# The last normalisation of an attention and mixture-of-experts layer moved into the expert loop

## Chip, core and metric

One core of a Trainium2 chip runs the whole program. The metric is device time in microseconds (us), median of three runs. The engines are TensorE (PE; PEld is its weight load), VectorE (DVE), ScalarE (ACT), GpSimd (POOL) and SyncE (SP). Each has its own queue and works it off in order; they wait for each other on semaphores.

## The reference, cut to what matters

Only the end of the layer is touched. `x` holds N = 8192 rows of C = 256 numbers; E = 8 experts, two per row, at most CAP = 1024 rows per expert, given out in the order of the rows.

```python
x = _layernorm(x + attention(x))
logits = relu(x @ rw1 + rb1) @ rw2 + rb2
vals, ids = top_k(logits, 2);  probs = softmax(vals)
pos = cumsum(one_hot(ids_f, E), axis=0) - 1          # place in the expert
keep = pos_tok < CAP
disp = zeros((E, CAP, C)).at[ids_f, pos_c].add(xr * keep)
h  = relu(einsum('enc,ech->enh', disp, ew1) + eb1)
eo = einsum('enh,ehc->enc', h, ew2) + eb2
y  = (eo[ids_f, pos_c] * probs * keep).reshape(B, T, 2, C).sum(axis=2)
out = _layernorm(x + y)          # (x - mean) / sqrt(var + 1e-5)
```

A row that found no place in either of its experts is only normalised; the others get one or two contributions first.

## The kernel before, in words

`program` runs five stages: `project_heads`, `attend`, `mix_and_route`, `experts`, `normalize`. Each is a block: all engines meet at its end before the next begins.

`mix_and_route` normalises the rows for the first time, stores them in DRAM as `z` (`z_rows` in the profile) and scatters each row with three tags behind it (its number `ROW_ID`, its first choice `FIRST`, the logit gap `GAP`) into `disp` (`dispatched`). That scatter is an indirect DMA of POOL (line 1366): 128 rows a call, without adding, with a bounds check.

`experts` goes over 16 halves of an expert (`HALVES`; half q belongs to expert q // 2), each 512 rows in TT = 4 tiles of 128. For a half, PE runs `first(q)` (eight groups of six matmuls into the four banks `hid_ps`, line 1802), `turn(q + 1)` (transposes of the next rows, 1788) and `second(q)` (96 matmuls, 1819). ACT writes each hidden group twice (`hid_high`, 1860, and `hid`, a ring of two, 1863); DVE subtracts the two (`hid_low`, 1933) and signals `hid_done`. From its fifth group on, `first(q)` waits for the `hid_low` of four groups earlier. At the end of a half DVE's `add_bias(q)` adds the bias (`eo_sum`, 1914) and multiplies by the row's share (`eo`, 1922). POOL then adds the four tiles to `z` with four indirect DMAs that accumulate (1769). DVE also reads the tags of each half (`read_tags`) and turns them into shares (`weights_of`). SP loads rows (1748, a ring of four) and the experts' weights. The weights are split into a high and a low part once per expert (ACT 1837 and 1840, DVE 1880).

`normalize` then loads all of `z` in 16 chunks of 512 rows (SP, 1990), and for each chunk DVE takes statistics of four tiles (2021, 2024), ACT the root (2001), DVE the factor and the shift (2028, 2030), ACT scales three tiles (2006) and POOL the fourth (1984); SP stores the chunk (1994).

The two loops of POOL and of DVE that the change rewrites:

```python
            for q in range(HALVES):            # POOL
                pool.wait_ge(eo_weighed, TT * (q + 1))
...
            for q in range(HALVES):            # DVE
                read_tags(q)
```

Of the kernel before, what the change touches and what calls it, by code (L numbers as in the profile page):

```python
# [42 lines left out]
TAGS = 3  # L43
ROW = C + TAGS
ROW_ID, FIRST, GAP = C, C + 1, C + 2
# [19 lines left out]
class Carried:  # L65
# [4 lines left out]
    def __init__(self, nc, ctx):  # L70
# [11 lines left out]
        self.rw1_in = s.sem("rw1_in")  # L82
# [725 lines left out]
def attend(nc, a, d, kept, first):  # L808
# [10 lines left out]
    with ExitStack() as ctx:  # L819
# [53 lines left out]
        def _(sp):  # L873
# [31 lines left out]
            def first_rows():  # L905

                for i in range(2):
                    sp.wait_ge(y_out[i], 16 * G * NC // 2)
                load_sums(sp, d, slice(0, EARLY), kept.sums[:], kept.sums_in[0])
                load_values(sp, d, 0, kept.yk, kept.rows_in[0])  # L910
                sp.dma_start(kept.xr[:], x_src[0]).then_inc(kept.rows_in[0], 16)
                sp.dma_start(kept.rw1[:], a["rw1"].rearrange("(k p) n -> p k n", p=P)).then_inc(kept.rw1_in, 16)
# [139 lines left out]
        def _(pool):  # L1052
# [5 lines left out]
            nc.gpsimd.tensor_copy(empty_rows[:, :, ROW_ID].bitcast(U32), empty_ids[:]).then_inc(empty_set, 1)  # L1058
# [90 lines left out]
def mix_and_route(nc, a, d, kept, early):  # L1149
# [8 lines left out]
    with ExitStack() as ctx:  # L1158
# [20 lines left out]
        row_ids = sb("row_ids", [P, B * NC, TT])  # L1179
# [295 lines left out]
        def _(act):  # L1475
# [33 lines left out]
            ready(act, kept.rw1_in, 16)  # L1509
# [9 lines left out]
        def _(dve):  # L1519
# [86 lines left out]
            def place(c, n):  # L1606
# [18 lines left out]
                v.tensor_copy(tags[:, :, ROW_ID].bitcast(U32), row_ids[:, ci])  # L1625
# [62 lines left out]
def experts(nc, a, d, early):  # L1688


    HALVES = 2 * E
    RING = 4
    with ExitStack() as ctx:
# [4 lines left out]
        rows = sb("rows", [P, RING, TT, ROW])  # L1698
        row_ids = sb("row_ids", [P, RING, TT], U32)
        is_first = sb("is_first", [P, RING, TT])  # L1700
        other = sb("other", [P, RING, TT])
        ratio = sb("ratio", [P, RING, TT])
        total = sb("total", [P, RING, TT])
        share = sb("share", [P, RING, TT])
# [10 lines left out]
        eo = sb("eo", [P, 2, TT, C])  # L1715
        xt_ps = [ps(f"xt{i}", [P, CH]) for i in range(KC)]
# [3 lines left out]
        rows_in = [sem(f"rows_in{i}") for i in range(RING)]  # L1720
        turned = sem("turned")
# [10 lines left out]
        expert_added = sem("expert_added")  # L1732
        share_step = sem("share_step")
        other_done = sem("other_done")
        ratio_done = sem("ratio_done")
        share_done = sem("share_done")
        added = [sem(f"added{i}") for i in range(2)]
        block = ctx.enter_context(nc.Block())

        rows_src = d["disp"].rearrange("(h t p) c -> h p t c", p=P, t=TT)  # L1740

        @block.sync
        def _(sp):
            def load_rows(q):
                if q >= RING:
                    sp.wait_ge(turned, KC * (q - RING + 1))
                    sp.wait_ge(other_done, q - RING + 1)
                sp.dma_start(rows[:, q % RING], rows_src[q]).then_inc(rows_in[q % RING], 16)

            for q in range(RING):  # L1750
                load_rows(q)
            for q in range(HALVES):
# [4 lines left out]
                if q + RING < HALVES:  # L1757
                    load_rows(q + RING)
                if q % 2 and e < E:
                    sp.wait_ge(eo_done, 2 * (q + 1))  # L1760
                    early.load_biases(sp, e, e % SUBS)

        @block.gpsimd
        def _(pool):
            for q in range(HALVES):
                pool.wait_ge(eo_weighed, TT * (q + 1))
                pool.sem_inc(early.due, 1)
                for t in range(TT):
                    pool.indirect_dma_start(  # L1769
                        d["z"], bass.IndirectOffsetOnAxis(ap=row_ids[:, q % RING, t:t + 1], axis=0),  # L1770
                        eo[:, q % 2, t, :], None, compute_op=ALU.add,
                    ).then_inc(added[q % 2], 16)
                if q % 2:
                    for i in range(2):
                        pool.wait_ge(added[i], 16 * TT * (q // 2 + 1))
                    pool.sem_inc(expert_added, 1)
# [54 lines left out]
        def _(act):  # L1831
# [16 lines left out]

            high_w1(0)
            rows_of(0)  # L1850
            high_w2(0)
            for q in range(HALVES):
# [12 lines left out]
                act.wait_ge(other_done, q + 1)  # L1865
                nc.scalar.activation(ratio[:, q % RING], other[:, q % RING], ACT.Exp).then_inc(ratio_done, 1)
                if q + 1 < HALVES:
                    rows_of(q + 1)
                if q % 2 == 0 and q // 2 + 1 < E:
                    high_w1(q // 2 + 1)  # L1870
                    high_w2(q // 2 + 1)

        @block.vector
        def _(dve):
# [14 lines left out]
            def read_tags(q):  # L1889
                at = q % RING  # L1890
                dve.wait_ge(rows_in[at], 16 * (q // RING + 1))
                if q >= RING:
                    dve.wait_ge(expert_added, q // 2 - 1)
                nc.vector.tensor_copy(row_ids[:, at], rows[:, at, :, ROW_ID].bitcast(U32))
                nc.vector.tensor_scalar(is_first[:, at], rows[:, at, :, FIRST], rev[:, q // 2:q // 2 + 1], 2.0,
                                        ALU.is_equal, ALU.mult).then_inc(share_step, 1)
                dve.wait_ge(share_step, 2 * q + 1)
                nc.vector.scalar_tensor_tensor(other[:, at], is_first[:, at], -1.0, rows[:, at, :, GAP],
                                               ALU.add, ALU.mult).then_inc(other_done, 1)

            def weights_of(q):
                at = q % RING
                dve.wait_ge(ratio_done, q + 1)
                nc.vector.tensor_scalar(total[:, at], ratio[:, at], 1.0, None, ALU.add).then_inc(share_step, 1)
                dve.wait_ge(share_step, 2 * q + 2)
                nc.vector.reciprocal(share[:, at], total[:, at]).then_inc(share_done, 1)

            def add_bias(q):
# [7 lines left out]
                dve.wait_ge(share_done, q + 1)  # L1916
                if q >= 2:
                    dve.wait_ge(expert_added, q // 2)
# [222 lines left out]
```

## Time and profile before

| what | us |
|---|---|
| median of 3 runs | 2834.35 (2833.57 to 2836.03) |
| the profiled execution | 2832.26 |
| its span in the profile | 2830.2 |
| last matmul ends | 2767.7 |
| from there to the block's end (last adds land) | 15.8 |
| the stage `normalize` | 46.7 |

Of the span PE is busy for 95%, DVE 74%, ACT 63%, POOL 27%. These shares are means over stages. In the expert stage PE is busy in all of the time; behind its last matmul it has nothing to do. The table's lower lines come from the view by stretches and from the timelines of the engines; a row of a timeline gives start, length, engine, line, operation, tiles and, in brackets, the idle time before it with what ended it.

### The profile page before, as it was taken

Reading aid. Unit: us, or ns where it says so; the run is one execution under the profiler, and the core shown is the slowest. Engines: PE = TensorE matmul, PEld = TensorE weight load, DVE = VectorE, ACT = ScalarE, POOL = GpSimd, SP = SyncE. Lnnn points to the kernel's source line nnn. Section 1 sums busy time; section 2 is a strip of 40 time slices with the busy share of each in tenths; the row PEclk is TensorE's granted clock in tenths of the full one; section 3 lists DMA queues with packets and bytes.
Section 4 is the critical chain, followed back from the end, with each engine's and each line's share of the span. In section 5 each row is a group of like instructions: output and inputs, shape, how many; then the busy total and the mean of one; then the engine's idle time right before and its main releaser. Section 6 shows DMA issues by size and latency. Waiting matters only on the chain. (4 is left out here: it accounts for less than half of the span.)

```text
span 2830.2 us, 46886 instructions
## 1 busy us (share of the span) xinstructions
PE 2698.1 (95%) x16154; PEld 1866.2 (66%) x16154; DVE 2090.3 (74%) x5500; ACT 1786.0 (63%) x3322; POOL 761.2 (27%) x721
## 2 busy tenths in 40 slices
PE   8999989999999999999999999999889996999991
PEld 7888845666655566666665566555467774999991
DVE  7888879888887888888888888887255553545444
ACT  5666626677777777776777766777644443655554
POOL 7888820100100110110010010011125553222222
PEclk9999979999999999999999999999999997999995
DMA  7878863243432432533433233341074432343317
GB/s 231 279 266 284 282 158 87 65 111 82 113 98 76 109 92 57 132 83 90 103 97 90 71 91 90 92 98 43 10 226 153 130 105 78 77 103 85 72 23 245
DMA packets 241853, 337.91 MB, mean 119 GB/s; under 512 B 37986, under 2 KB 125195, under 8 KB 240336
## 3 DMA queue, kind: packets, MB, share of 16 engines
q1 hardware_dynamic: 223952, 311.72, 38.6%
q0 software_dynamic: 17664, 23.19, 4.1%
q8 instruction: 129, 2.11, 0.3%
q14 instruction: 108, 0.88, 0.1%
HBM read 191.47 MB, written 152.86 MB: 122 GB/s over the span
## 5 line engine op out<-in xcount | busy, mean ns | idle before, releaser
L1044 ACT ACTIVATE att_probs<-att_score_bank 128x512 f32<-128x512 f32 (+1 forms) x2240 | 1126.7, 596 | 459.2 <-PE att_score_bank L987 449.3
L1091 DVE TENSOR_REDUCE att_partial_max<-att_max_bank 128x1 f32<-128x512 f32 x1536 | 979.8, 682 | 174.5 <-PE att_max_bank L973 172.8
L987 PE MATMUL att_score_bank<-att_q_st,att_k_st 98*128 98x512 f32 (+3 forms) x1792 | 578.6, 381 | 7.8 <-DMA att_q_st<-att_max_rows 6.0
L973 PE MATMUL att_max_bank<-att_k_st,att_q_st 96*128 96x512 f32 (+3 forms) x1792 | 569.1, 373 | 1.6 <-DVE att_partial_max L1091 0.8
L1073 POOL TENSOR_SCALAR_AFFINE_SELECT att_probs<-att_probs 128x512 f32<-128x512 f32 x256 | 162.6, 637 | 1496.2 <-ACT att_probs L1044 1496.1
L1004 PE MATMUL att_acc_bank<-att_probs,att_v_st 128*32 128x512 f32 (+3 forms) x5120 | 528.2, 536 | 0.0
L1095 DVE CUSTOM_DVE_ANT_0 att_edge_sum<-att_max_bank,first_edge 128x256 f32<-128x256 f32 (+3 forms) x1024 | 459.5, 483 | 65.5 <-PE att_max_bank L973 64.7
L987 PEld LDWEIGHTS att_score_bank<-att_q_st,att_k_st 98*128 98x128 f32 x1792 | 319.4, 189 | 165.6 <-ACT att_probs L1044 82.2
L973 PEld LDWEIGHTS att_max_bank<-att_k_st,att_q_st 96*128 96x128 f32 x1792 | 329.3, 190 | 134.4 <-DVE att_partial_max L1091 52.6
L1004 PEld LDWEIGHTS att_acc_bank<-att_probs,att_v_st 128*32 128x32 f32 x5120 | 136.2, 109 | 248.0 <-issue 141.0
L288 POOL TENSOR_TENSOR proj_op_low<-proj_turned,proj_op_high 128x512 fp32r<-128x512 f32 x192 | 244.8, 1299 | 45.6 <-ACT proj_op_high L448 43.3
L1860 ACT ACTIVATE exp_hid_high<-exp_hid_bank,exp_b 128x512 fp32r<-128x512 f32 x128 | 88.3, 690 | 157.7 <-PE exp_hid_bank L1802 147.7
L1769 POOL DMA_INDIRECT z_rows<-exp_eo,exp_row_ids x64 | 108.5, 1695 | 287.4 <-DVE exp_eo L1922 241.5
L973 PE MATMUL att_max_bank<-first_k,att_q_st 96*128 96x512 f32 (+3 forms) x432 | 169.1, 413 | 6.7 <-DMA att_v_st<-v_tokens 6.0
L1500 ACT ACTIVATE mix_hid<-mix_hid_bank,mix_rb 128x512 f32<-128x512 f32 x128 | 87.9, 686 | 135.5 <-PE mix_hid_bank L1419 135.5
L1366 POOL DMA_INDIRECT dispatched<-mix_x,mix_scatter_idx x128 | 129.2, 1010 | 146.6 <-DVE mix_x L1627 110.9
L448 ACT ACTIVATE proj_op_high<-proj_turned 128x512 fp32r<-128x512 f32 x192 | 121.3, 632 | 67.5 <-DVE proj_turned L517 65.8
L987 PE MATMUL att_score_bank<-att_q_st,first_k 98*128 98x512 f32 (+3 forms) x432 | 150.6, 398 | 0.0
L1933 DVE TENSOR_TENSOR exp_hid_low<-exp_hid,exp_hid_high 128x512 fp32r<-128x512 f32 x128 | 88.6, 692 | 83.8 <-ACT exp_hid L1863 83.8
L1819 PE MATMUL exp_eo_bank<-exp_w_high,exp_hid_high 128*128 128x256 f32 x512 | 146.1, 285 | 0.0
L1819 PE MATMUL exp_eo_bank<-exp_w_high,exp_hid_low 128*128 128x256 f32 x512 | 144.9, 283 | 0.0
L1819 PE MATMUL exp_eo_bank<-exp_w_low,exp_hid_high 128*128 128x256 f32 x512 | 144.9, 283 | 0.0
(239 smaller groups left out, 4228.2 us busy)
## 6 DMA issues: line engine op xcount, KB each, us to landing
qk_parts<-proj_parts SPq DMA_DIRECT2D x64, 1024.0 KB, 5.2
att_k_st<-qk_parts SPq DMA_DIRECT2D x168, 256.0 KB, 6.6
att_q_st<-qk_parts SPq DMA_DIRECT2D x159, 256.0 KB, 4.6
v_tokens<-proj_v_tok SPq DMA_DIRECT2D x64, 256.0 KB, 4.6
att_v_st<-v_tokens SPq DMA_DIRECT2D x64, 256.0 KB, 7.5
y_heads<-kept_y_raw SPq DMA_DIRECT2D x64, 256.0 KB, 2.3
exp_w<-in_ew SPq DMA_DIRECT2D x16, 1024.0 KB, 8.4
first_q<-qk_parts SPq DMA_DIRECT2D x33, 256.0 KB, 4.5
```

What stands on the lines that cost most here:

```text
L288: nc.gpsimd.tensor_tensor(op_low[:, c % OPS, i], turned[:, c % 2, i], op_high[:, c % OPS, i].bitcast(F32), ALU.subtract).then_inc(lows_don ...
L448: nc.scalar.activation(op_high[:, c % OPS, i], turned[:, c % 2, i], ACT.Copy).then_inc(highs_done, 1)
L973: last = nc.tensor.matmul(max_ps[u % MAXB][:, at:end], q_tile(n)[0:3 * L, head, tile * P:(tile + 1) * P], k_tile(g, kb)[0:3 * L, head, 0:e ...
L987: last = nc.tensor.matmul(score_ps[h % SCOREB][:, i * (CH - q0):(i + 1) * (CH - q0)], k_tile(g, kt // TT)[:, j + i, (kt % TT) * P:(kt % TT ...
L1004: last = nc.tensor.matmul(acc[j * L:(j + 1) * L, q0:CH], v_st[:, g % 2, kt // TT, kt % TT, j * L:(j + 1) * L], probs[:, k % PROBS, j, q0:C ...
L1044: nc.scalar.activation(probs[:, k % PROBS, j:j + heads, q0:CH], score_ps[h % SCOREB][:, 0:heads * (CH - q0)].rearrange("p (j n) -> p j n", ...
L1073: nc.gpsimd.affine_select(out=block_probs, in_=block_probs, pattern=[[0, HG], [1, P]], compare_op=ALU.is_ge, fill=zero, base=0, channel_mu ...
L1091: nc.vector.tensor_reduce(partial_max[:, m % 2, j * TT + t, kb:kb + 1], bank[:], AX.X, ALU.max).then_inc(unit_reduced, 1)
L1095: last = nc.vector.tensor_tensor_reduce(out=edge_sum[:, u % MAXB, at:end], in0=bank[:, at:end], in1=edge[:, CH - end + at:CH], scale=1.0, ...
L1366: pool.indirect_dma_start(d["disp"], bass.IndirectOffsetOnAxis(ap=scatter_idx[:, c[1] % SUBS, kt:kt + 1], axis=0), x1[:, c[1] % ROUND, kt ...
L1769: pool.indirect_dma_start(d["z"], bass.IndirectOffsetOnAxis(ap=row_ids[:, q % RING, t:t + 1], axis=0), eo[:, q % 2, t, :], None, compute_o ...
L1819: last = nc.tensor.matmul(eo_ps[i][:, t, :], x[:, m, part], w[:, sub, m], start=(m == 0 and n == 0), stop=(m == MC - 1 and n == 2))
```

## The change

- A row carries its number twice: as a place in `z` and as a place in the output. So there are four tags. All tags of all halves are read with one load of 8192 pieces of 16 bytes (`tags`), and all shares are computed in half 0. The load of the rows leaves the tags out; its ring has three buffers instead of four.
- After each half, POOL waits until its four adds have landed (`half_added`).
- `normalize` is gone. In halves 10 to 14 SP loads the chunks c0 to c15 (`LOADED_IN`), each group as soon as the adds of halves 0 to q - 1 have landed. Statistics, roots, scaling and stores of the chunks stand in halves 10 to 15 and behind them, on the same engines as before; DVE takes some statistics between its `hid_low` (`STATS_FIRST`) and some ahead of `add_bias` (`STATS_SECOND`).
- A chunk loaded in half q lacks the adds of halves q and later. So the rows of halves 10 to 13 (h10 to h13) are gathered again from `z` by indirect DMAs, four per half, normalised, and scattered over the output by four more (`gather`, `fix`).
- For halves 14 and 15 nothing is added to `z` any more: their rows are gathered into `eo`, DVE adds the contribution there, and the rows are normalised and scattered. `add_bias(14)` waits for the gathers of both halves.
- The buffers are five spare ones, the raw weights of experts that are already split, and `eo`.

```diff
+LOADED_IN = {10: (0, 1, 2), 11: (3, 4, 5), 12: (6, 7, 8), 13: (9, 10), 14: (11, 12, 13, 14, 15)}
+STATS_FIRST = {11: ("c1", "c2"), 12: ("c5",), 13: ("c7", "c8"), 14: ("h10", "h11"), 15: ("c13", "h12")}
+STATS_SECOND = {10: ("c0",), 11: ("c3", "c4"), 12: ("c6",), 13: ("c9", "c10"), 14: ("c11", "c12"), 15: ("h13", "c14", "c15")}
...
+def norms_in(q):
+    return STATS_SECOND.get(q - 1, ()) + STATS_FIRST.get(q, ())
...
+            sp.dma_start(tags[:], d["disp"].rearrange("(h t p) c -> p h t c", p=P, t=TT)[:, :, :, C:ROW]).then_inc(tags_in, 16)
...
+                if q in LOADED_IN:
+                    sp.wait_ge(half_added, q)
...
+                    for i in LOADED_IN[q]:
+                        load_chunk(i)
...
+            def gather(q, group):
+                for t in range(TT):
+                    pool.indirect_dma_start(
+                        unit(f"h{q}")[:, t, :], None, d["z"],
+                        bass.IndirectOffsetOnAxis(ap=ids[:, q, t, 0:1], axis=0)).then_inc(gathered[group], 16)
+
+            def fix(q, group):
+                pool.wait_ge(act_result, results(f"h{q}", TT - 1, 2))
+                pool.wait_ge(dve_result, results(f"h{q}", 0, 2))
...
+                        out_rows, bass.IndirectOffsetOnAxis(ap=ids[:, q, t, 1:2], axis=0),
+                        unit(f"h{q}")[:, t, :], None, bounds_check=bounds[group], oob_is_err=False,
...
+            for q in range(LAST):
+                add(q)
+                if q == 11:
+                    pool.wait_ge(weights_split, 2 * E)
+                    gather(10, 0)
+                    gather(11, 0)
+                if q == LAST - 1:
+                    pool.wait_ge(stored[0], 16 * 6)
+                    pool.wait_ge(stored[1], 16 * 3)
+                    gather(12, 1)
+                for u in norms_in(q + 1):
+                    if q + 1 > 10 and is_chunk(u):
+                        norm_chunk(u)
+            gather(13, 1)
+            fix(10, 0)
+            fix(11, 0)
+            gather(LAST, 2)
+            gather(LAST + 1, 2)
...
+            pool.wait_ge(stored[2], 16 * 2)
+            pool.wait_ge(fixed[0], 16 * 2 * TT)
+            fix(12, 1)
+            norm_chunk("c14")
+            norm_chunk("c15")
+            fix(13, 1)
...
+            fix(LAST, 2)
+            fix(LAST + 1, 2)
...
+                if 2 <= q < LAST:
+                    dve.wait_ge(half_added, q - 1)
+                if q == LAST:
+                    dve.wait_ge(gathered[2], 16 * 2 * TT)
...
+            all_moments("h13")
+            all_moments("c14")
+            finish_half("h13")
+            all_moments("c15")
+            scales_of("c14")
+            all_moments("h14")
+            scales_of("c15")
+            add_bias(HALVES - 1)
+            all_moments("h15")
+            finish_half("h14")
+            finish_half("h15")
```

POOL's queue at the end of the expert stage, before: the last halves' adds, four calls each, then the next stage (`fin`).

```order
L1769 DMA z_rows<-exp_eo,exp_row_ids 9216x256 [waits exp_added0,exp_added1,exp_eo_weighed]
L1769 DMA z_rows<-exp_eo,exp_row_ids 9216x256 x3
L1769 DMA z_rows<-exp_eo,exp_row_ids 9216x256 [waits exp_eo_weighed]
L1769 DMA z_rows<-exp_eo,exp_row_ids 9216x256 x3
L1693 UNCONDITIONAL_BRANCH [waits exp_added0,exp_added1]
L1979 UNCONDITIONAL_BRANCH [waits barrier_Pool_Activation_PE_DVE_SP_gather]
L1981 MEMSET fin_eps 128x1
```

The same queue now, from the adds of half 13 to the gathers of halves 14 and 15 (L1908 adds, L1879 gathers, L1897 scales a chunk's tile, L1888 scatters over the output; `raw` and `spare` are buffers of chunks):

```order
L1908 DMA z_rows<-exp_eo,exp_ids 9216x256 [waits exp_in_raw5,exp_eo_weighed,exp_in_raw4]
L1908 DMA z_rows<-exp_eo,exp_ids 9216x256 x3
L1879 DMA exp_w<-z_rows,exp_ids 128x256 [waits exp_added,exp_stored1,exp_stored0]
L1879 DMA exp_w<-z_rows,exp_ids 128x256 x3
L1897 TENSOR_SCALAR exp_w<-exp_w,exp_rstd,exp_shift 128x256 [waits exp_norm_ready] x2
L1879 DMA exp_w<-z_rows,exp_ids 128x256 x4
L1888 DMA out<-exp_w,exp_ids 8192x256 [waits exp_act_result,exp_dve_result]
L1888 DMA out<-exp_w,exp_ids 8192x256 x3
L1888 DMA out<-exp_w,exp_ids 8192x256 [waits exp_act_result,exp_dve_result]
L1888 DMA out<-exp_w,exp_ids 8192x256 x3
L1879 DMA exp_eo<-z_rows,exp_ids 128x256 x8
```

The adds of halves 14 and 15 are gone; 24 calls of POOL stand between the landing of half 13's adds and the last gather.

DVE's queue in half 14, now, from the statistics of c12 through `add_bias(14)` into half 15:

```order
L2139 BN_STATS exp_stats<-exp_spare 128x6 [waits exp_moments_done,exp_in_spare1]
L2139 BN_STATS exp_stats<-exp_spare 128x6 [waits exp_moments_done] x3
L2144 BN_AGGR exp_moments<-exp_stats 128x2 [waits exp_stats_done] x4
L2107 TENSOR_TENSOR exp_eo_sum<-exp_eo_bank,exp_b 128x512 [waits exp_eo_ready,exp_b_in1]
L2107 TENSOR_TENSOR exp_eo_sum<-exp_eo_bank,exp_b 128x512 [waits exp_eo_ready]
L2122 SCALAR_TENSOR_TENSOR exp_eo<-exp_eo_sum,exp_share,exp_eo 128x256 [waits exp_eo_done,exp_gathered2]
L2122 SCALAR_TENSOR_TENSOR exp_eo<-exp_eo_sum,exp_share,exp_eo 128x256
L2122 SCALAR_TENSOR_TENSOR exp_eo<-exp_eo_sum,exp_share,exp_eo 128x256 [waits exp_eo_done]
L2122 SCALAR_TENSOR_TENSOR exp_eo<-exp_eo_sum,exp_share,exp_eo 128x256
L2179 TENSOR_TENSOR exp_hid_low<-exp_hid,exp_hid_high 128x512 [waits exp_hid_high_done]
```

The `hid_low` of half 15 (L2179) now stands behind a wait on POOL's last gathers (`exp_gathered2`); before, no wait on POOL other than the landing of earlier adds stood there.

## Rows read from the trace of the kernel before

**Rows 1.** Stretches at the end: busy us (instructions) per engine, clock, DMA.
```profile
2745.10:2767.70 22.60, 22.58 (x146) 20.48 (x144) 8.60 (x19) 10.23 (x17) 6.81 (x4) 1.00 0.20 24
2767.70:2783.50 15.80, 0.00 (x0) 0.00 (x0) 1.74 (x5) 0.00 (x0) 6.19 (x4) 0.66 0.29 33
2783.50:2830.20 46.70, 0.00 (x0) 0.00 (x0) 29.67 (x160) 30.66 (x65) 9.03 (x17) 0.50 0.98 360
```

**Rows 2.** Timeline of PE: `first(14)`, its first and its 25th matmul.
```profile
2721.79 0.40 PE L1802 MATMUL exp_hid_bank<-exp_rows_high,exp_w_high 128*128 128x512 f32 x1
...
2727.26 0.39 PE L1802 MATMUL exp_hid_bank<-exp_rows_high,exp_w_high 128*128 128x512 f32 x1
```

**Rows 3.** Indirect DMAs of POOL: duration (ns min/median/max); landing in us from the issue.
```profile
L1769 POOL DMA_INDIRECT z_rows<-exp_eo,exp_row_ids x64: 1540/1558/2019, 2421.6 to 2776.5; - x64
...
DMA to landing us min/median/max: 3.7/4.1/8.5
...
L1366 POOL DMA_INDIRECT dispatched<-mix_x,mix_scatter_idx x128: 980/983/1273, 2099.7 to 2381.2; - x128
...
DMA to landing us min/median/max: 2.1/2.4/5.4
```

**Rows 4.** Timeline of POOL: first, second and last add of half 12.
```profile
2701.21 1.55 POOL L1769 DMA_INDIRECT z_rows<-exp_eo,exp_row_ids  x1 [15.58 <-DVE exp_eo L1922]
2703.06 1.79 POOL L1769 DMA_INDIRECT z_rows<-exp_eo,exp_row_ids  x1 [0.31 <-issue]
...
2707.01 1.92 POOL L1769 DMA_INDIRECT z_rows<-exp_eo,exp_row_ids  x1 [0.30 <-issue]
```

**Rows 5.** The adds behind the last matmul, with DVE idle.
```profile
L1769 POOL DMA_INDIRECT z_rows<-exp_eo,exp_row_ids x4: 1547/1548/1549, 2770.9 to 2776.5; - x4
```

**Rows 6.** Timeline of DVE: weight split of half 12; `add_bias(13)` and the next `hid_low`.
```profile
2690.47 4.49 DVE L1880 TENSOR_TENSOR exp_w_low<-exp_w,exp_w_high 128x2048 fp32r<-128x2048 f32 x2 [0.98 <-ACT exp_w_high L1837]
...
2721.99 0.69 DVE L1914 TENSOR_TENSOR exp_eo_sum<-exp_eo_bank,exp_b 128x512 f32<-128x512 f32 x1 [5.07 <-PE exp_eo_bank L1819]
2722.60 1.13 DVE L1922 TENSOR_SCALAR exp_eo<-exp_eo_sum,exp_share 128x256 f32<-128x256 f32 x4
...
2724.73 0.69 DVE L1933 TENSOR_TENSOR exp_hid_low<-exp_hid,exp_hid_high 128x512 fp32r<-128x512 f32 x1 [0.58 <-ACT exp_hid L1863]
```

**Rows 7.** Timelines of DVE and POOL in `normalize`: arrival of c0 and c2; statistics to POOL's tile of one chunk.
```profile
2786.68 1.40 DVE L2021 BATCH_NORM_STATS2 fin_stats<-fin_z 128x6 f32<-128x256 f32 x4 [17.23 <-DMA fin_z<-z_rows]
2790.77 1.40 DVE L2021 BATCH_NORM_STATS2 fin_stats<-fin_z 128x6 f32<-128x256 f32 x4 [0.32 <-DMA fin_z<-z_rows]
...
2794.48 1.40 DVE L2021 BATCH_NORM_STATS2 fin_stats<-fin_z 128x6 f32<-128x256 f32 x4
...
2796.07 0.14 DVE L2028 RECIPROCAL fin_rstd<-fin_std 128x4 f32<-128x4 f32 x1
...
2796.51 0.56 POOL L1984 TENSOR_SCALAR fin_result<-fin_z,fin_rstd,fin_shift 128x256 f32<-128x256 f32 x1 [1.29 <-DVE fin_shift L2030]
```

**Rows 8.** Chain that ended last: ACT's work for one chunk (start, us, what).
```profile
2796.19 0.30 ACT fin_std L2001
2796.49 1.55 ACT fin_result L2006 x3
```

**Rows 9.** Stores of 512 KB chunks, landing from the issue: alone in mid-kernel; the last ones.
```profile
DMA to landing us min/median/max: 5.3/5.4/5.6
...
DMA to landing us min/median/max: 7.5/7.6/7.7
```

**Rows 10.** Stretch at the start of half 0, after 21 us without a matmul; columns as Rows 1.
```profile
2393.50:2397.00 3.50, 3.10 (x7) 2.48 (x8) 2.39 (x2) 1.44 (x2) 0.00 (x0) 0.50 0.22 67
```

**Rows 11.** Row loads issued at the start; last `hid_low` of half 0; a load of 32-byte pieces.
```profile
2386.61 2.23 SPq L1748 DMA_DIRECT2D exp_rows<-dispatched  x4
...
2407.97 0.69 DVE L1933 TENSOR_TENSOR exp_hid_low<-exp_hid,exp_hid_high 128x512 fp32r<-128x512 f32 x1 [0.68 <-ACT exp_hid L1863]
...
mix_rw<-in_rw SPq DMA_DIRECT2D x1, 32.0 KB, 6.0
```

More of the change, by code:

```diff
@@ new lines, in experts @@
+        homes = {f"c{i}": (f"spare{i}", spare[:, i]) for i in range(SPARE)}
+        homes |= {f"c{5 + i}": (f"raw{i}", raw_weights(0, i)) for i in range(4)}
+        homes |= {u: (f"raw{4 + i}", raw_weights(1, i)) for i, u in enumerate(("c9", "c10", "h10", "h11"))}
+        homes |= {f"c{11 + i}": (f"spare{i}", spare[:, i]) for i in range(SPARE)}
+        homes |= {f"h{12 + i}": (f"raw{i}", raw_weights(0, i)) for i in range(2)}
+        homes |= {f"h{LAST + i}": (f"eo{i}", eo[:, i]) for i in range(2)}
@@ L1742, in _, with unit @@
+        home_in = {}
+        loaded_at = {}
+        for i in range(B * NC):
+            place = homes[f"c{i}"][0]
+            if place not in home_in:
+                home_in[place] = sem(f"in_{place}")
+            loaded_at[i] = home_in[place], 16 * (1 + sum(homes[f"c{k}"][0] == place for k in range(i)))
+        def unit(u):
+            return homes[u][1]
         @block.sync
@@ L1761, in _ @@
                     early.load_biases(sp, e, e % SUBS)
+                if q > 10:
+                    for u in norms_in(q):
+                        if is_chunk(u):
+                            store_chunk(u)
+            for u in ("c14", "c15"):
+                store_chunk(u)
+            for group, (at, end) in enumerate(STORED_IN):
+                sp.wait_ge(stored[group], 16 * (end - at))
         @block.gpsimd
         def _(pool):
-            for q in range(HALVES):
-                pool.wait_ge(eo_weighed, TT * (q + 1))
+            pool.memset(eps[:], EPS).then_inc(eps_set, 1)
+            bounds = [pool.to_reg(6 * CH - 1), pool.to_reg(11 * CH - 1), pool.to_reg(N - 1)]
+            def gather(q, group):
[6 more added lines that the diff above has]
+                pool.wait_ge(dve_result, results(f"h{q}", 0, 2))
                 pool.sem_inc(early.due, 1)
@@ L1871, in _ @@
                     high_w2(q // 2 + 1)
+                if q > 10:
+                    for u in sorted(norms_in(q), key=is_chunk):
+                        norm(u)
+            for u in ("h13", "c14", "c15", "h14", "h15"):
+                deviation(u)
+                norm(u)
         @block.vector
@@ L1929, in _ @@
             for q in range(HALVES):
-                read_tags(q)
+                tiles = [(u, t) for u in STATS_FIRST.get(q, ()) for t in range(TT)]
                 for m in range(MC):
@@ L2051, in const_arrays @@
     row = np.arange(P)
+    chunk, tile = np.arange(B * NC)[None, :, None], np.arange(TT)
     return {
@@ L2122, in program @@
         kept_ctx.close()
-        experts(nc, a, d, early)
-    normalize(nc, d, out)
+        experts(nc, a, d, early, out)
 def kernel(**inputs):
```

342 lines of the change are left out of this document (205 added, 137 removed).

## The prediction

> **What bounds the kernel now.** I read the stretches at the end first [rows 1]. In half 15 PE is busy 22.58 of 22.60 us; DVE and ACT have half of it free. Behind the last matmul (2767.7) come 15.8 us in which the last adds are issued and land, then 46.7 us of `normalize`, with DVE busy 29.67 and the DMA engines for 0.98 of the time. So there are 62.5 us to win, and in the expert halves nothing costs time unless it delays PE. PE is delayed where a `hid_low` comes late: the 25th matmul of `first(q)` (its fifth group, 5.47 us behind the first) waits for the first `hid_low` of the half [rows 2]. Half 14 starts at 2721.8 and half 15 at 2745.1, so a half is 23.3 us, and halves 12 and 13 start at 2675.2 and 2698.5. The profiled execution took 2832.26 us, the span 2830.2 and 2.1 around it; the median is 2.1 above the execution. I sum against the execution and add the difference to the median.
>
> **What costs nothing.** The mixing stage writes one tag more per row; the row ring of three is refilled a half ahead; DVE's work on tags goes from 15 halves. None of it has PE waiting in the trace of before. In halves 10 to 12 the chunks of a group are issued as the half starts, and the first lands about 3.1 us later (loads from 2783.5, statistics at 2786.68 [rows 7]), each further one about 2.05 later (c2 4.09 behind c0), ahead of their use. The statistics between the `hid_low` take 0.35 each, and DVE has 0.6 to 0.7 us free ahead of a `hid_low` [rows 6]. The cover is gone if ACT falls behind; its three scalings (1.55 us) and a root (0.30) per chunk [rows 8] fit in its free half.
>
> **The price of a gather or a scatter over the output.** Before has no gather. The nearest row is the plain scatter of 128 rows (L1366): 0.98 us, landing 2.4 behind its issue. The accumulating add (L1769) takes 1.56, landing 4.1 [rows 3]; in half 12, with the time between calls, one comes every (2707.01 - 2701.21) / 3 = 1.93 us, the gap being 0.30 [rows 4]. I take the plain scatter, since neither new call accumulates, and the same gap: 1.28 a call, 5.1 for four. Ends: 0.98 with the gap hidden, and 1.93.
>
> **Halves 12 and 13.** POOL must wait for the weight split of half 12 before h10 and h11 may land in the raw weights: it ends at 2694.96 [rows 6], and three chunks' factors (0.44 each, reciprocal at 2796.07 to POOL's tile at 2796.51 [rows 7]) stand ahead: 2696.3. Eight gathers go to 2706.6, three tiles (0.56 + 0.05 each) to 2708.5. The adds of half 12 start then, not at 2701.21, and where they landed at 2707.01 + 4.1 = 2711.1 [rows 3, 4], 9.9 us after their first start, they now land at 2718.5. SP then loads c9 and c10: 2721.9 and 2723.9. DVE stands ahead of `add_bias(13)` for their statistics (1.6 a chunk), to 2725.5; the multiplications end at 2727.9 instead of 2723.7, and the first `hid_low` of half 14, at 2724.73 before [rows 6], is done at 2728.7. PE wanted it at 2727.26 [rows 2]: a stall of 1.5 us.
>
> **Half 14 into half 15.** The adds of half 13 start at 2728.7 and land at 2738.6. Only then may POOL gather h12 (5.1), scale two tiles (1.2), gather h13, scatter h10 and h11, gather h14 and h15 (five times 5.1): 31.9 us, to 2770.6; the last call starts at 2769.6 and lands at 2772.0. `add_bias(14)`, reached by DVE about 2747.5, waits for it some 24 us, and behind it stand all `hid_low` of half 15. Four multiplications (1.4) and one `hid_low` (0.7) later it is 2774.1. PE's half 15, moved by 1.5 to 2746.6, wanted that at 2752.05 and stands 22 us; its fifth group goes from 2745.1 + 5.47 = 2750.55 to 2774.1, 23.5 later. After 21 us without a matmul the granted clock was 0.50, the lower level (1.2 GHz), for 3.1 us of matmuls [rows 10]; I count half of these as loss, 1.6. The last matmul ends at 2767.7 + 23.5 + 1.6 = **2792.8**, 25.1 later.
>
> **Behind it.** The last `hid_low` comes at 2783.4; DVE then has four factors (1.6, to 2785.0), the scaling of half of h12 (0.7) and the statistics of h13 and c14 (1.6 each). ACT, for h12 and three chunks 11 tiles at 0.52 [rows 8], is free at about 2790.6. Root, factor, scaling of h13, c14, c15 alternate between the two; c15 has its factor at 2796.1. `add_bias(15)` (1.3 + 1.4) follows the last matmul, to 2798.8, then statistics and scaling of h14 and h15, to 2803.5. POOL scatters h12 from 2786.9, scales two tiles, scatters h13 to 2801.8 (landing at 2803.2); c15's store, issued at 2797.6, lands 5.3 later [rows 9] at 2802.9. Then h14 and h15 go out, 10.3 us to 2813.5; the last starts at 2812.5 and lands at 2814.9. With 0.5 to the end of the span (the last store of before, 7.6 from its issue [rows 9], ends about as far ahead of it) that is 2815.4, **22.6** us behind the last matmul instead of 62.5.
>
> **Sum.** +25.1 for the stalls, -39.9 for the tail: -14.8. The execution comes to 2817.5, the median to 2834.35 - 14.8 = **2819.5**.
>
> **A rule beside it.** Of four adds in half 12, beside DVE's work, the first takes 1.55, the second 1.79 and the last 1.92 us; with DVE idle all take 1.55 [rows 4, 5]. The plain scatter's median is its minimum to 0.003 us, beside DVE's work too [rows 3]. The Trainium skill (SBUF — State Buffer, the trap "DVE blocks DMA") says that POOL can't write descriptors while DVE holds the port that both share. The adds agree with it, the plain scatters show next to none. By that rule, with 0.3 on every second of 16 gathers in halves 12 to 14 (an estimate from the adds), the sum would be 2.4 higher, 2821.9; I keep the scatter's row.
>
> **Rivals.**
> (a) *The gathers cost what the adds cost.* 24 calls lie on the path (8 for h10 and h11 do only in part, but then 4, 4, 8 in half 14 and 8 scatters there): at 1.93 instead of 1.28 that is 15.6, and the landing 1.7 later: 2819.5 + 17.3 = 2836.8, within 0.2% of before. For it: a gather waits for reads at 128 places in DRAM. Against: it adds nothing up, and writes to 128 places took 0.98. The other way, with no gap between calls, 24 times 0.30 are won: 2812.3, and 2810.7 if the clock doesn't fall.
> (b) *PE doesn't stall*, because the last gathers land before 2747.5: 2819.5 - 25.1 + 1.5 = about 2796. For it would be that POOL's calls overlap; against, that its adds of before come one by one with 0.30 between [rows 4], and that half 13's adds alone land at 2738.6.
> (c) *Slower: the tags arrive late in half 0.* The one load has 8192 pieces of 16 bytes; a load with 1024 pieces of 32 bytes landed after 6.0 us [rows 11]. In proportion that is up to 48 us from about 2388.5, behind the row loads [rows 11], so 2436.5. DVE reads the tags behind the last `hid_low` of half 0 (2407.97 + 0.69 = 2408.7 [rows 11]), ahead of the split of half 1's rows. A landing after 2408.7 holds DVE at once, and PE when `second(0)` is done; in full this is 28 us: 2847.6. Against: the pieces go to 16 DMA engines side by side, and much of the 6.0 is latency that doesn't grow. The Trainium skill (DMA: Bandwidth & Descriptors, Measured) gives some 10.5 ns a packet; one after another, 8192 would take 86 us by an estimate from it. The 1024 pieces would be 10.8 us by that and landed in 6.0, so the trace speaks against one after another.
> (d) That the change doesn't do what it says (the chunks wait for loads in half 12, or `normalize` comes back as a chain behind the last matmul): the tail's bound is 46.7 again [rows 1], 2843 with the stalls. DVE's and ACT's lists behind the last matmul are short, so little is left for it.
>
> **Chances.** The forecast 0.68, (a) 0.14, (b) 0.05, (c) 0.07, (d) 0.02, and 0.04 for what I don't see. The range goes from 2811 (no gaps, no fall of the clock) to 2840 (above (a)); (b), (c) and (d) are left out. A measurement here tells 0.2%, 5.7 us, from no change. Faster, below 2828.7: the forecast with most of its own range, (b) and a quarter of (a), 0.74; slower, above 2840: (c), (d) and some of the unseen, 0.11; the rest, 0.15.
>
> **What the profile after would show.** Right: a wait of DVE at the multiplications of half 14 for POOL's gathers, of about 24 us; a PE gap of about 22 us in half 15; calls of gather and scatter near 0.98; the span's end some 23 us behind the last matmul; c9's statistics ending the wait ahead of `add_bias(13)`. Wrong: calls near 1.6 (rival a); PE without a gap in half 15 (b); DVE waiting for the tags in half 0 (c). What overturns it most easily is POOL's row of 24 calls: 0.1 us a call is 2.4 us.

## The result: 0.2% faster, and where the rest of the gain went

| | before | after |
|---|---|---|
| median of 15 runs, us | 2835.81 (2832.98 to 2841.36) | 2830.33 (2827.54 to 2837.07) |
| ratio, 95% interval | | 0.998 (0.9973 to 0.9987) |
| the profiled execution, its span | 2832.26, 2830.2 | 2829.24, 2827.5 |

The change wins 5.5 us; 14.8 were forecast, and 2830.3 lies inside the range. Almost every step came as told, at some 3 us more, but behind the last scatter's landing stood 6.7 us where the sum had 0.5.

The stages ahead of the experts, whose work hardly changes, end up to 8 us apart from one execution to another. So I compare from the end of the mixing stage (where POOL's drain begins): before 446.5 us to the end of the span, after 442.0, 4.5 less. Of these, 384.0 and 412.1 go by until the last matmul ends, and 62.5 and 29.9 come behind it. The forecast was 409.1 and 22.6.

The waits of the expert stage of the kernel after (engine, line, what it waited for: us in all, times, longest):

```profile
PEld exp_hid_bank L1973 <- DVE exp_hid_low L2179: 25.9, 2, 22.7
PE exp_hid_bank L1973 <- DVE exp_hid_low L2179: 25.0, 2, 22.3
DVE exp_eo L2122 <- DMA exp_eo<-z_rows,exp_ids: 24.7, 1, 24.7
...
DVE exp_stats L2139 <- DMA exp_w<-z_rows: 9.7, 2, 8.6
```

Before, PE waited for no `hid_low` at all in this stage. Now it does twice: 25.0 us, of which 22.3 in half 15. One wait of DVE, 24.7 us for the gathers into `eo`, stands behind that.

The timeline of POOL in the kernel after: the last add of half 12, the first gather behind half 13's adds, the first and the last gather into `eo`.

```profile
2718.15 1.56 POOL L1908 DMA_INDIRECT z_rows<-exp_eo,exp_ids  x1 [0.30 <-issue]
...
2742.91 1.03 POOL L1879 DMA_INDIRECT exp_w<-z_rows,exp_ids  x1 [3.07 <-DMA z_rows<-exp_eo,exp_ids]
...
2764.42 0.99 POOL L1879 DMA_INDIRECT exp_eo<-z_rows,exp_ids  x1 [0.30 <-issue]
...
2773.26 0.95 POOL L1879 DMA_INDIRECT exp_eo<-z_rows,exp_ids  x1 [0.30 <-issue]
```

From 2742.91 to 2774.2 POOL has no idle time but the 0.30 between calls. Eight gathers that DVE needs come last in that row.

The timeline of DVE: statistics of c9 and c10, `add_bias(14)`; and of PE: the fifth group of half 15.

```profile
2725.29 1.41 DVE L2139 BATCH_NORM_STATS2 exp_stats<-exp_w 128x6 f32<-128x256 f32 x4 [8.64 <-DMA exp_w<-z_rows]
2728.01 1.40 DVE L2139 BATCH_NORM_STATS2 exp_stats<-exp_w 128x6 f32<-128x256 f32 x4 [1.03 <-DMA exp_w<-z_rows]
...
2776.11 1.67 DVE L2122 SCALAR_TENSOR_TENSOR exp_eo<-exp_eo_sum,exp_share,exp_eo 128x256 f32<-128x256 f32 x4 [24.67 <-DMA exp_eo<-z_rows,exp_ids]
```
```profile
2778.44 0.80 PE L1973 MATMUL exp_hid_bank<-exp_rows_high,exp_w_high 128*128 128x512 f32 x1 [22.27 <-DVE exp_hid_low L2179]
```

The chain is all there: gathers land, DVE weighs, one `hid_low`, PE goes on. Its first matmul after the gap takes 0.80 us instead of the 0.40 of [rows 2].

The gathers and scatters themselves, by line (duration in ns min/median/max, landing in us), take POOL as long as [rows 3] gave for the plain scatter:

```profile
L1879 POOL DMA_INDIRECT exp_w<-z_rows,exp_ids x16: 946/973/1462, 2698.7 to 2752.8; - x16
L1879 POOL DMA_INDIRECT exp_eo<-z_rows,exp_ids x8: 947/950/991, 2764.4 to 2773.3; - x8
...
DMA to landing us min/median/max: 2.7/2.8/6.8
```
```profile
L1888 POOL DMA_INDIRECT out<-exp_w,exp_ids x16: 980/981/1096, 2754.1 to 2806.2; - x16
L1888 POOL DMA_INDIRECT out<-exp_eo,exp_ids x8: 979/980/981, 2809.4 to 2818.4; - x8
```

The gathers into `eo` land 2.7 to 2.9 us behind their start, those of h12 and h13, beside the loads of c11 to c15, 4.6 to 6.8. No engine's wait hangs on these.

And the end: the last scatter in POOL's timeline, and the instructions that close the block (line 1729, POOL's queue).

```profile
2818.42 0.98 POOL L1888 DMA_INDIRECT out<-exp_eo,exp_ids  x1 [0.30 <-issue]
```
```profile
L1729 POOLq COMPARE_BRANCH  x1: 46/46/46, 2820.9 to 2820.9; - x1
L1729 POOLq DRAIN  x1: 6257/6257/6257, 2821.0 to 2821.0; - x1
```

The last scatter has landed by 2820.9, and then POOL drains for 6.26 us, until 2827.3. No engine and no DMA works in that time. The same instruction stood in the trace of before, at the end of the expert stage and of the mixing stage, and my sum had left it out:

```profile
L1693 POOLq DRAIN  x1: 2982/2982/2982, 2780.3 to 2780.3; - x1
```
```profile
L1158 POOLq DRAIN  x1: 2669/2669/2669, 2383.7 to 2383.7; - x1
```

### The profile page after: what moved, and what is told of

Same layout as the page of the kernel before. It is cut to its first block and busy times, and to the rows that moved or that the text cites. A ratio compares the mean times of both kernels' runs of the same rounds, so it can differ in the third digit from the quotient of the medians.

```text
span 2827.5 us, 46946 instructions
## 1 busy us (share of the span) xinstructions
PE 2702.5 (96%) x16154; PEld 1869.7 (66%) x16154; DVE 2098.1 (74%) x5498; ACT 1790.0 (63%) x3325; POOL 795.7 (28%) x761
## 5 line engine op out<-in xcount | busy, mean ns | idle before, releaser
L1908 POOL DMA_INDIRECT z_rows<-exp_eo,exp_ids x56 | 94.7, 1691 | 223.2 <-DVE exp_eo L2119 210.2
L2179 DVE TENSOR_TENSOR exp_hid_low<-exp_hid,exp_hid_high 128x512 fp32r<-128x512 f32 x128 | 88.5, 692 | 75.1 <-ACT exp_hid L2046 74.9
```

## The experiments

Two questions: is POOL's queue order what costs PE 25 us (theory Q), and what sets the length of the drain? All runs in one table. Each ratio is to runs of the kernel before taken beside that run, so it is not the quotient of the medians shown; "from mixing" counts from the end of the mixing stage of the one profiled execution.

| run | median us | ratio to before | last matmul, from mixing | behind it | sum |
|---|---|---|---|---|---|
| before | 2835.81 | | 384.0 | 62.5 | 446.5 |
| after | 2830.33 | 0.998 (0.9973 to 0.9987) | 412.1 | 29.9 | 442.0 |
| b0_before_again | 2834.81 (1 run) | | 385.3 | 62.2 | 447.5 |
| b1_fourth_tag | 2836.11 | 1.0005 (0.9996 to 1.0015) | 383.9 | 62.9 | 446.8 |
| e1_gathers_first | 2815.04 | 0.9924 (0.9907 to 0.994) | 389.6 | 32.8 | 422.4 |
| e2_gathers_later | 2827.05 | 0.996 (0.9946 to 0.9974) | 408.1 | 29.7 | 437.8 |
| e3_both | 2809.78 | 0.9901 (0.9884 to 0.9918) | 385.5 | 32.8 | 418.3 |
| d1_wait_on_sync | 2830.27 | 0.9977 (0.9966 to 0.9989) | 412.8 | 28.2 | 441.0 |
| d2_no_scatters | 2807.17 (1 run) | | 402.5 | 16.1 | 418.6 |
| d3_no_gathers | 2801.06 (1 run) | | 385.0 | 27.8 | 412.8 |
| f1_drain_midway | 2807.03 | 0.9892 (0.9875 to 0.9908) | 388.4 | 30.6 | 419.0 |
| f2_earlier_halves | 2808.64 | 0.9903 (0.9887 to 0.992) | 392.7 | 25.9 | 418.6 |
| f3_drain_earlier | 2805.49 | 0.9884 (0.9868 to 0.9901) | 389.9 | 26.9 | 416.8 |

**The order in POOL's queue.** e1_gathers_first puts the last gathers first:

```diff
                 if q == LAST - 1:
+                    gather(LAST, 2)
+                    gather(LAST + 1, 2)
                     pool.wait_ge(stored[0], 16 * 6)
...
             fix(11, 0)
-            gather(LAST, 2)
-            gather(LAST + 1, 2)
```

> The gathers of h14 and h15 stand directly behind the landing of half 13's adds, ahead of the gathers of h12 and h13 and of the scatters of h10 and h11 (the gather of h13 gets a semaphore of its own). Theory Q (the place in POOL's queue holds PE): in the changed kernel the eight calls start at 2764.4, here at about 2742.9; 20 of the 22.3 us in which PE stands in half 15 go, DVE's wait of 24.7 us at the multiplications of half 14 falls to about 4, median about 2810. Rival P (POOL's whole row of calls sets the end, in whatever order it stands): the PE gap goes, but the end moves by less than 5 us, 2826 to 2830. Rival H: DVE now waits for h12, gathered later, between the hid_low of half 15: PE gap of 5 to 10 us there, 2815 to 2820.

The waits of e1_gathers_first:

```profile
DVE exp_eo L2122 <- DMA exp_eo<-z_rows,exp_ids: 3.0, 1, 3.0
...
PE exp_hid_bank L1973 <- DVE exp_hid_low L2179: 2.4, 2, 1.8
```

PE's wait goes from 25.0 to 2.4, the last matmul comes 22.5 us earlier, the time falls by 15 and not by 20. Theory Q holds. H falls, though the median lies at the edge of its range: PE's gap in half 15 is 0.6 us. P has a part in it: behind the last matmul it takes 2.9 us more than in the kernel after, because POOL, with the same number of calls, is now late for the scatters of h12 to h15.

e2_gathers_later moves the gathers of h10 and h11 behind half 12's adds:

```diff
-                if q == 11:
+                if q == 12:
                     pool.wait_ge(weights_split, 2 * E)
                     gather(10, 0)
                     gather(11, 0)
```

> The gathers of h10 and h11 stand behind half 12's adds instead of ahead of them. Theory Q2 (the adds of half 12, 11 us late behind eight gathers, make c9 late and so the hid_low of half 14): the PE gap of 2.9 us at the fifth group of half 14 goes; half 13's adds start about 5.7 us earlier (2727 instead of 2732.7), all calls behind them too, and PE, which follows the last gather, ends 5 to 6 us earlier: median about 2824.6. Rival: the gathers are now in the way of half 13's adds by as much, and nothing is won: 2829 to 2831.

```profile
PE exp_hid_bank L1973 <- DVE exp_hid_low L2179: 20.7, 1, 20.7
```

One gap is left instead of two: that of half 14 is gone, so it did come from c9 and c10 behind late adds. Of the 5 to 6 us hoped for, 4.2 came (437.8 against 442.0).

e3_both makes both edits.

> Both moves of POOL's calls. By theory Q with Q2: PE doesn't stand in halves 14 and 15 (under 2 us in all), the last matmul ends about 27 us earlier, near 2770; the tail behind it stays about 30 us, median about 2803. Rival P: POOL's 40 calls behind half 13's adds bound the end: not below 2815.

The waits of e3_both:

```profile
DVE exp_eo L2122 <- DMA exp_eo<-z_rows,exp_ids: 2.7, 1, 2.7
...
PE exp_hid_bank L1973 <- DVE exp_hid_low L2179: 0.3, 1, 0.3
```

PE runs as before the change (385.5 against 384.0), which settles that all of its 25 us hung on the place of 16 gathers in POOL's queue. The tail is 32.8 instead of the 30 expected, and the median 2809.78 instead of 2803: rival P's floor of 2815 is broken, but POOL's row is what bounds the tail now. From the first gather into `eo` to the last scatter of h13 its timeline has next to no idle time but the 0.30 between calls.

**The drain.** d1_wait_on_sync takes the last wait off POOL:

```diff
             fix(LAST + 1, 2)
-            pool.wait_ge(fixed[2], 16 * 2 * TT)
...
                 sp.wait_ge(stored[group], 16 * (end - at))
+            sp.wait_ge(fixed[2], 16 * 2 * TT)
```

> Only the last wait of the changed kernel moves: SyncE instead of POOL waits until the last scatters have landed, so that POOL's drain, 6.26 us in the trace, starts when the last call is issued and not at its landing, 1.5 us later. Theory F (the drain is work of its own with a fixed length): it ends 1.5 us earlier, span 1.5 shorter. Rival L (the drain waits for something of the DMAs that ends at its own time): it is 1.5 us longer and the end stays. Rival S: the long drain comes from the wait ahead of it; it falls to about 3 us, and the span by 3 to 5 us.

The last call and the drain in d1_wait_on_sync (the drain's row begins when POOL's queue reaches it, while calls ahead of it still run):

```profile
2821.67 0.98 POOL L1889 DMA_INDIRECT out<-exp_eo,exp_ids  x1 [0.30 <-issue]
```
```profile
L1729 POOLq DRAIN  x1: 13014/13014/13014, 2815.9 to 2815.9; - x1
```

It ends at 2828.9, 6.3 us behind the last call's end (2822.65); in the kernel after it ended 7.9 behind it. So it is work of fixed length that needn't wait for the landing (theory F), and the tail is 1.7 us shorter. In the ratio (0.9977 against 0.998) that can't be told.

d2_no_scatters and d3_no_gathers each leave out 24 of the 104 calls, and with them part of the layer's output. The diff is that of d2_no_scatters; d3_no_gathers does the same in `gather`:

```diff
                 for t in range(TT):
-                    pool.indirect_dma_start(
-                        out_rows, bass.IndirectOffsetOnAxis(ap=ids[:, q, t, 1:2], axis=0),
...
+                    pool.sem_inc(fixed[group], 16)
```

> The changed kernel without its 24 scatters over the output (the rows of halves 10 to 15 stay as the chunks left them): for POOL's drain at the end, 6.26 us. Theory G (the 24 gathers make it longer than the 2.67 and 2.98 us of before): about 6 us still. Theory S (the scatters do): 3 us or less. Theory K (every kind of call since the last drain costs about 3): about 6. Theory R (only calls issued shortly before count): under 1 us. Besides, PE's gap in half 15 shrinks by the 10.3 us of eight scatters, to about 12.

> The changed kernel without its 24 gathers (the scatters write what lies in the buffers): theory G: the drain falls to about 3 us. Theory S, K and R: about 6. By theory Q (the place in POOL's queue holds PE) DVE doesn't wait at the multiplications of half 14 and PE has no gap in half 15: the last matmul ends 22 to 25 us earlier than in the changed kernel, near 2773 on its clock.

The drains of d2_no_scatters and d3_no_gathers:

```profile
L1729 POOLq DRAIN  x1: 4293/4293/4293, 2800.9 to 2800.9; - x1
```
```profile
L1729 POOLq DRAIN  x1: 4297/4297/4297, 2794.8 to 2794.8; - x1
```

None of the four theories gave 4.3 in both. It is the number of calls, whatever their kind: 24 fewer take 1.96 us off, 0.082 a call. The stages of the kernel before that came without indirect DMAs agree. In `attend` and in `normalize`, where POOL issues no DMA, its drain ends 0.07 and 0.08 us behind its last instruction. In `project_heads` POOL issues 16 plain loads, and its drain ends 1.4 us behind its last instruction, which ended at 350.3, although the last load had been issued 67 us before the drain:

```profile
L164 POOLq DRAIN  x1: 2738/2738/2738, 348.9 to 348.9; - x1
```

On the other question both are as theory Q has it: without gathers no gap of PE and the last matmul 27 us earlier (22 to 25 were expected); without the eight scatters ahead of the last gathers PE's gap in half 15 is 12.0.

From that came f1_drain_midway, which is e3_both plus one line:

```diff
                 add(q)
+                if q == 11:
+                    pool.drain()
```

> The kernel with both moves of POOL's calls (e3_both) plus one explicit drain of POOL behind the adds of half 11, where POOL is idle. Theory N (the drain takes 0.082 us for each indirect call beyond some 28 since the drain before: 64 calls 2.98, 80 calls 4.29 twice, 104 calls 6.26): 48 calls are drained there in about 1.6 us, 56 are left, the last drain takes about 2.3 us instead of 6.09, and the median falls by 3.8 to about 2806. Rival T (the length is set by what runs at the end, not by the calls since the last drain): 6.1 as in e3_both, same time.

Its drains, midway (line 1918) and at the end:

```profile
L1918 POOLq DRAIN  x1: 3962/3962/3962, 2694.1 to 2694.1; - x1
```
```profile
L1729 POOLq DRAIN  x1: 4618/4618/4618, 2802.3 to 2802.3; - x1
```

Theory N's direction is right and its offset wrong; rival T falls. 48 calls took 3.96, 56 took 4.62: 0.0825 for each call since the drain before, none free. The last drain fell by 1.5 us, not by 3.8. In the sum it doesn't show (419.0 against 418.3): behind the last matmul 2.2 us are won, but PE came to it 2.9 us later. The traces say what these are: PE's gap in half 15 is 1.9 us instead of 0.3, and behind it PE needs 18.9 us to its last matmul instead of 17.2, because the granted clock was at 0.50, the lower level, for a stretch there (in e3_both it stayed at 1.00). Whether the longer gap is chance no run tells.

**Putting it together.** f2_earlier_halves also brings the gathers of h10 and h11 forward to where half 11's adds have landed, and their scatters into half 13, with the buffers of c5 to c10 exchanged and the two drain edits:

```diff
+                if q == 11:
+                    pool.wait_ge(weights_split, 2 * (E - 1))
+                    gather(10, 0)
+                    gather(11, 0)
+                    pool.drain()
+                if q == 12:
+                    pool.wait_ge(stored[0], 16 * 6)
+                    fix(10, 0)
+                    fix(11, 0)
...
             gather(13, 3)
-            fix(10, 0)
-            fix(11, 0)
```

> All that the runs point to: the gathers of h14 and h15 first, a drain midway, SyncE waiting for the last scatters, and the gathers of h10 and h11 in half 12 ahead of its adds' due time, into buffers that are free by then (c5 to c10, h10, h11 change places), so that their scatters go out in half 13 and not behind the last adds. Theory P2 (in e3_both the tail is POOL's row: 40 calls behind half 13's adds, no idle time up to the scatter of h15): 8 calls fewer there take 7 to 10 us, with 3.8 and 1.6 from the drain: median about 2797. Rival V (DVE's and ACT's alternation over h12, h13, c14, c15 is the bound behind the last matmul): only the drain's part, about 2804. Rival C (c7 and c8, loaded later, hold the adds of half 12 and PE with them): 2805 or more, with a PE gap in half 13 or 14.

The tail shrinks by 6.9 us (25.9 against 32.8), as P2 says, and PE loses 7.2, so that the median is 2808.64 and not 2797. The two drains again go by the calls: 56 end 4.63 us behind the last of them, 48 end 3.97 behind. DVE's waits in f2_earlier_halves say where PE loses:

```profile
DVE exp_stats L2142 <- DMA exp_w<-z_rows: 6.8, 1, 6.8
...
PE exp_hid_bank L1976 <- DVE exp_hid_low L2182: 5.8, 2, 4.2
DVE exp_stats L2142 <- DMA exp_spare<-z_rows: 5.4, 1, 5.4
```

It was neither V nor quite C: c9, not c7, was late, because half 12's adds, due near 2703.5, started at 2711.7 behind eight gathers and the drain. That is the gap of half 14, 1.5 us; the one of 4.2 is in half 15. f3_drain_earlier moves that drain behind half 10's adds:

```diff
                     gather(11, 0)
-                    pool.drain()
...
+                if q == 10:
+                    pool.drain()
```

> As f2_earlier_halves, but POOL's drain midway stands behind the adds of half 10, where POOL has some 10 us free, and not between the gathers of h10, h11 and the adds of half 12, which it held until 2711.7 where they were due near 2703.5. If that delay was what PE lost in f2_earlier_halves (its last matmul ended 7 us later after the mixing stage than in e3_both, with gaps of 4.2 and 1.6), the gaps go (under 2 us in all) and the tail stays short: from the mixing stage's end to the end of the span 412 to 414 us instead of 418.6, median about 2802. Last drain, by 0.0825 us a call since the drain before and 60 calls: 4.95 us. Rival: the adds of half 12 are still late behind eight gathers; c9 and c10 hold DVE and PE as in the changed kernel: 417 us or more, 2806 to 2809.

```profile
PE exp_hid_bank L1977 <- DVE exp_hid_low L2183: 2.8, 1, 2.8
```

One gap of 2.8 is left and 416.8 us in all, between what the two theories gave. The gap of half 14 is gone, so that one did come from the drain ahead of half 12's adds. The gap that is left is in half 15 and has another source than the rival's eight gathers, which the timelines of f3_drain_earlier show: DVE's products of half 13, the last scatter of h11, the first add of half 13.

```profile
2728.20 1.16 DVE L2123 TENSOR_SCALAR exp_eo<-exp_eo_sum,exp_share 128x256 f32<-128x256 f32 x4
```
```profile
2730.58 1.30 POOL L1889 DMA_INDIRECT out<-exp_w,exp_ids  x1 [0.30 <-issue]
...
2732.94 1.60 POOL L1909 DMA_INDIRECT z_rows<-exp_eo,exp_ids  x1 [0.17 <-issue]
```

The products are done by 2729.4, but until 2732.8 POOL is at work on the eight scatters of h10 and h11 and a chunk's tile, which this kernel puts ahead of half 13's adds; the gathers into `eo`, for which DVE and then PE wait, start when those adds have landed. It is the queue's order once more. In f2_earlier_halves the adds of half 13 stand behind the same scatters (2733.95; products done by 2730.5). No run moves them. A gap here costs more than itself: behind those of 2.8 and of 4.2 PE needs 18.8 us to its last matmul, against 17.2 behind the 0.3 of e3_both, again with the granted clock at 0.50 for a stretch.

The last drain of f3_drain_earlier ends 5.0 us behind the last call, for 60 calls (60 x 0.0825 = 4.95). With 2805.49 it is the fastest of the kernels that compute everything, 1.2% below before and 1% below the change as it was; against f1_drain_midway its lead is inside the intervals.

**What the earlier stages cost.** b0_before_again is the kernel before once more, b1_fourth_tag writes the row's number twice (the places that write it are widened alike):

```diff
-TAGS = 3
+TAGS = 4
```

> The kernel before, unchanged, for a second profile of it: how far the start of the mixing stage and its length move from one execution to another. In the first profile the stage runs from 2042.5 to 2383.7, 341.2 us; the five kernels with the change have 342.2 to 343.4. If that is chance, this profile has 341 to 343.5 too; if the fourth tag costs it, 341.2 within 0.5.

> The kernel before with nothing but a fourth tag in each row (the row's number twice). Theory M (the tag costs the mixing stage 1.7 us): its mixing stage takes 342.2 to 343.4 us as in the changed kernels, median 1 to 2 us above before, within noise. Rival: 341.2 within 0.5, and the extra time in the changed kernels comes from elsewhere. The expert stage reads rows one tag wider: no change there.

The mixing stage begins where POOL's drain of the stage ahead begins (lines 819 of these two kernels) and ends at line 1158's. In b0_before_again and in b1_fourth_tag:

```profile
L819 POOLq DRAIN  x1: 2961/2961/2961, 2042.7 to 2042.7; - x1
```
```profile
L1158 POOLq DRAIN  x1: 2669/2669/2669, 2385.3 to 2385.3; - x1
```
```profile
L819 POOLq DRAIN  x1: 2957/2957/2957, 2044.5 to 2044.5; - x1
```
```profile
L1158 POOLq DRAIN  x1: 2669/2669/2669, 2386.8 to 2386.8; - x1
```

342.6 us without the fourth tag and 342.3 with it, 341.2 in the first profile of before: a cost of the tag isn't shown. One below some 1 us isn't excluded by these profiles, nor by the ratio of 1.0005 (0.9996 to 1.0015).

## Why the prediction was wrong, by its own steps

**Right.** What holds PE, and through which waits. The price of a call (0.97 and 0.98 measured, 0.98 taken, 1.28 with the gap), which rival (a) doubted. DVE's wait in `add_bias(14)`: 24.7 against 24. PE's gap in half 15: 22.3 against 22. The tags: read with no wait.

```profile
L1842 SPq DMA_DIRECT2D exp_tags<-dispatched x1: 568/568/568, 2390.1 to 2390.1; - x1
...
DMA to landing us min/median/max: 9.7/9.7/9.7
```

The load with 8192 pieces landed after 9.7 us, so rival (c) falls: eight times the pieces of [rows 11] took 1.6 times as long. The Trainium skill (DMA: Bandwidth & Descriptors, Measured) puts a packet at some 10.5 ns, for DMAs issued from GpSimd; by an estimate from that, 86 us one after another and 5.4 spread over 16 engines: the trace, with a load issued by SP, is nearer to the second.

**Wrong by size: the stalls,** +28.1 instead of +25.1 until the last matmul. The fifth group of half 14 came 2.9 late (2.8 of it as a gap) instead of 1.5: the eight gathers of half 12, beside DVE's work, took 10.7 us with one at 1.46; three tiles took 2.4 instead of 1.8; the first add took 2.13; and c10 arrived 2.7 behind c9, not 2.05. Halves 0 to 13 gave 0.6, the wait of half 15 0.4. The fall of the clock was 2.1 instead of 1.6: from the gap to the last matmul's end PE needs 19.17 us, and 17.11 in the kernel before. The stretches of the kernel after behind the gap (PE's granted clock is the third number from the end):

```profile
2777.50:2782.00 4.50, 3.56 (x8) 2.81 (x9) 4.22 (x12) 2.44 (x5) 0.00 (x0) 0.50 0.00 0
2782.00:2798.00 16.00, 15.61 (x113) 14.69 (x111) 12.00 (x46) 12.33 (x27) 5.63 (x7) 0.98 0.27 88
```

Ahead of 2782 the granted clock is 0.50, the lower level (1.2 GHz), as in [rows 10]; behind it 0.98, nearly all at the upper one (2.4 GHz).

The gathers of half 12, with DVE at work, took 1.07 us on average, the eight behind each other with DVE idle 0.95 to 0.99. That is 0.1 a call, not 0.3 on every second. But the mean hides what the timelines of POOL and DVE show: the four gathers of half 12 that start while DVE runs a `hid_low` (which reads two tiles in SBUF) all end 0.82 us behind that instruction's end, and the other four, beside statistics and products, take 0.95 to 1.04. Beside the longer subtractions of the weight split, in f3_drain_earlier, a gather took 2.25 us and ended 0.82 behind the first of the two. In the kernel after and in f3_drain_earlier:

```profile
2703.74 0.69 DVE L2179 TENSOR_TENSOR exp_hid_low<-exp_hid,exp_hid_high 128x512 fp32r<-128x512 f32 x1 [0.87 <-ACT exp_hid L2046]
2703.79 1.46 POOL L1879 DMA_INDIRECT exp_w<-z_rows,exp_ids  x1 [0.30 <-issue]
```
```profile
2697.12 4.49 DVE L2079 TENSOR_TENSOR exp_w_low<-exp_w,exp_w_high 128x2048 fp32r<-128x2048 f32 x2 [1.00 <-ACT exp_w_high L2012]
2697.99 2.25 POOL L1880 DMA_INDIRECT exp_w<-z_rows,exp_ids  x1 [0.30 <-issue]
```

So the price is what is left of DVE's instruction, not a fixed sum. The rule of the Trainium skill that I weighed (SBUF — State Buffer, "DVE blocks DMA") agrees with this in kind; that the port is what the call waits for, no run shows.

**Wrong by a missing term: the end.** "With 0.5 to the end of the span" was taken from the last store of before [rows 9], in a stage where POOL issues no DMA and its drain ends 0.08 us behind its last instruction. The change makes POOL the last engine to finish, with 104 calls behind it in one block, and its drain of 6.26 us comes with that: 6.7 us from the last landing to the end, 6.2 more than I had. This is the step that failed. The 15.8 us of [rows 1] contained a drain of 2.98 that I took away with the tail without asking what it was: the last adds land at 2780.2, 12.5 us behind the last matmul, and not at the block's end as the table of before and the prediction have it. With that row as the term the forecast would have been some 3 us higher; that 104 calls make it 6.26, no row of before told. The rest of the tail was 1.1 longer than told (23.2 to the last landing instead of 22.1): the scatters of h14 start 11.8 behind the last matmul, not 10.7.

Together: 0.6 + 1.4 + 0.4 + 0.5 + 1.1 + 6.2, and 0.1 in small pieces, are the 10.3 by which 442.0 exceeds the forecast's 431.7. The forecast of 2819.5 was out by 10.8 in the median, of which 1.5 is that before itself came to 2835.81 in 15 runs. That my range held the result was luck: it reached that far by way of rival (a), whose reason was not the one at work; the chance of 0.74 for a gain past 0.2% was too high with the measured gain right at that line.

**Left open.** Why 64 calls in one block drain in 2.98, 80 in 4.29 and 104 in 6.26 (by 0.0825 a call 36, 52 and 76, always 28 fewer), and the 128 of the mixing stage in 2.67 (32), while 44, 48, 56 and 60 count in full in the kernels where an explicit drain parts the block. So the drain that grew from 2.98 to 6.26 is explained by its slope alone: 40 calls more at 0.082. What the missing 28 and 96 calls are, no run shows. In e2_gathers_later and e3_both it was 6.09, two calls' worth less. Nor does any run vary the rows of a call (128 in all of these).

## What to carry to other kernels

Work moved off the last stage into the loop is only hidden if the queue that it moves to has room where its result is due: here one engine's queue held 24 calls between a landing and a waiting engine, and putting the eight that someone waits for first was worth nearly three times what the whole change had won. When a change makes another engine finish last, look up how that engine finishes: what stood between its last work and the end of its block in an earlier stage belongs in the sum.

## What the hardware showed beyond expectation

POOL's drain at a block's end costs 0.0825 us for each indirect DMA issued since the last drain, at least up to 60 calls (48: 3.96, 56: 4.62, 60: 5.0), whether these add, gather or scatter, and long after they have landed. The 16 plain loads of `project_heads` cost as much (1.4 in all). It can be paid midway in idle time, and it needn't wait for the last landing: with that wait on SyncE the tail was 1.7 us shorter.

In the expert stage a call of POOL that starts while DVE subtracts one tile in SBUF from another ends a fixed time behind that instruction. In the kernel before, 30 of the 64 adds start so, and all end 1.42 to 1.46 us behind it; that is where the 1.79 and 1.92 of [rows 4] come from. In the kernel after and the runs it is 1.41 to 1.54 for adds and 0.82 to 0.86 for gathers and scatters, or their own length (1.55, 0.95, 0.98) where that ends later. Two gathers (e1_gathers_first, d2_no_scatters) and one add (after) that started within 0.04 us of DVE's instruction weren't held.
